# Self-attention loop of a two-layer decoder: VectorE takes maxima ahead of copies and row sums

## The chip, the core and the metric

The kernel runs on one core of a Trainium2 chip. The metric is the device time of one execution in microseconds. An engine takes its instructions in the order in which they were written for it; engines are tied to each other by semaphores alone. TensorE (PE) multiplies and transposes, VectorE (DVE), ScalarE (ACT) and GpSimd (POOL) do the rest, SyncE (SP) starts the transfers.

## What is computed

Two post-norm decoder layers on x (2 x 256 rows of 512). Each sublayer ends in `x = layernorm(x + sublayer(x))`. The change lies in one of the six sublayers, the self-attention of the second layer, with 32 heads of 16 and an ALiBi bias:

```python
qkv = hidden_states @ w_attn + b_attn
...
scores = jnp.einsum('bqhd,bkhd->bhqk', q, k) * SCALE
...
scores = jnp.where(causal[None, None], scores + bias[None], -jnp.inf)
attn = jax.nn.softmax(scores, axis=-1)
out = jnp.einsum('bhqk,bkhd->bqhd', attn, v).reshape(B, S, HIDDEN)
return out @ w_proj + b_proj
```

The sublayer behind it is a cross-attention on ctx_4096 (2 x 512 rows) with 8 key and value heads of 128. Its key and value projections don't depend on the self-attention, and the kernel computes them in the same loop.

## The kernel before

Everything is written out engine by engine in one block; no scheduler decides an order. The self-attention is a loop of 8 iterations i (the first and the last are written out, the middle six are a hardware loop of three times two). An iteration takes 4 heads and one 128-row tile of the context, in 8 units u. A unit is one head for one of the two batches: e = u // 4 names the pair of heads, u % 2 the batch. Beside each unit stand the products of the context projection as filler for TensorE.

What happens to a unit u, engine by engine:

- TensorE, `scores(u)` (L1714, L1715): 128 x 384 scores into bank 1 + u % 2.
- DVE, `maxima(u)` (L1274): for both row blocks, scores plus bias, negated, into `rowp[:, u % 2]`, and the row minimum into `nrm`.
- ScalarE, `exponentials(u)` (L796): two exponentials over `rowp`, in place, with the row sums into `zsum`.
- DVE, `two_parts(u)` (L1236, L1238): `rowp` into two float16 parts `phl`, a high one and the rest.
- TensorE, `transpose_probs(u)` (L1684), in TensorE's unit u + 2: six transposes into bank 3 + u % 2.
- `transposed_out(u)` copies them into `ptb`: for even u on DVE (L1243), for odd u on ScalarE (L784).
- TensorE, `probs_values(u)` (L1699), also in its unit u + 2: products with the values into bank 5.
- When the four units of a pair of heads are through, DVE's `rows_sum` (L1248) adds the three value parts out of bank 5 into `orow`, and `rows_out` (L1255, L1257, L1260) takes the reciprocal of the row sums and writes the scaled rows into `ao`.

TensorE's order in its unit u is `transpose_probs(u - 2)`, `scores(u)`, half of one context product (six matmuls, L1548 to L1550), `probs_values(u - 2)`, and in six of the eight units four more transposes: of the stacked queries and keys of the pair of heads to come (L1674, units 0, 1, 5, 6) or of normalised context keys (L1740, units 4, 7). `probs_values(u)` waits for the copy of its unit, and the first of a pair of heads also for the `rows_sum` of the pair before.

DVE also normalises the context keys: `key_sum` in units 2 and 4 (L1281, L1284), then a power on GpSimd, then `key_rows` in units 3 and 5 (L1290), for which TensorE's context products of units 4 and 6 wait (`k_row`). ScalarE's other work in the loop is copies out of PSUM: stacked queries and keys (L775, L778, L779), keys and values of the context (L809, L817), their squares (L803).

Before the change DVE does in its unit u: `rows_sum` (unit 6, and in unit 2 that of the iteration before), `two_parts(u - 1)`, in even units `transposed_out(u - 2)`, `maxima(u)`, then `key_sum` or `rows_out` or `key_rows`.

Of the kernel before, what the change touches and what calls it, by code (L numbers as in the profile page):

```python
# [41 lines left out]
def decoder_kernel(nc, x, ctx, ctxT, amask, w0T, m0T, qs, wfT, fbias, centT, asg,  # L42
                   waT, ba, wpT, bp, wqT, wkT, wvT, woT, nw, wbT, bb, raT, br, lb, const, out):
    with ExitStack() as st:
# [957 lines left out]
        def _(dve):  # L1002
# [227 lines left out]
            def two_parts(i, u):  # L1230

                dve.wait_ge(ex_done, i * 16 + 2 * u + 2)
                if not (isinstance(i, int) and i * 8 + u < 2):
                    dve.wait_ge(pt_psum, i * 8 + (u - 1))
                r = rowp[:, u % 2, :]
                dve.tensor_scalar(phl[:, u % 2, 0, :], r, PSCALE, None, ALU.mult).then_inc(ph_high, 1)  # L1236
                dve.wait_ge(ph_high, i * 8 + u + 1)
                dve.scalar_tensor_tensor(phl[:, u % 2, 1, :], r, PSCALE, phl[:, u % 2, 0, :], ALU.mult,  # L1238
                                         ALU.subtract).then_inc(phl_ready, 1)

            def transposed_out(i, u):
                dve.wait_ge(pt_psum, i * 8 + u + 1)
                dve.tensor_copy(ptb[:, 0, :], bank16f[3][:, 0:2 * KQ]).then_inc(pt_even, 1)  # L1243

            def rows_sum(i, e):

                dve.wait_ge(pv_done, i * 8 + 4 * e + 4)
                dve.tensor_reduce(orow[:].rearrange("p (a d) -> p a d", d=D1),  # L1248
                                  bank[5][:, 0:2 * T * 3 * D1].rearrange("p (a k d) -> p a d k", k=3, d=D1),
                                  AX_X, ALU.add).then_inc(pv_out, 1)  # L1250

            def rows_out(i, e):

                z = zsum[:, 8 * e:8 * e + 8]
                dve.tensor_scalar(zinv, z, PSCALE, None, ALU.mult).then_inc(o_sum, 1)  # L1255
                dve.wait_ge(o_sum, i * 4 + 2 * e + 1)
                dve.reciprocal(zinv, zinv).then_inc(o_sum, 1)  # L1257
                dve.wait_ge(pv_out, i * 2 + e + 1)
                dve.wait_ge(o_sum, i * 4 + 2 * e + 2)
                dve.tensor_tensor(ao[:, :, bass.ds(i * 4 * D1 + 2 * e * D1, 2 * D1)].rearrange("p t (h d) -> p t h d", d=D1),  # L1260
                                  orow[:].rearrange("p (t h d) -> p t h d", h=2, d=D1),
                                  zinv.rearrange("p (t h) -> p t h", h=2).unsqueeze(3).broadcast_to([P, T, 2, D1]),
                                  ALU.mult).then_inc(o_out, 1)

            def dve_body(i, first=False):
                def maxima(u):

                    dve.wait_ge(sc_done, i * 8 + u + 1)
                    if u % 2 == 0:
                        dve.wait_ge(bias_ready, i * 4 + u // 2 + 1)  # L1270
                    dve.sem_inc(dve_passed, 1)
                    for q in range(2):
                        cols = slice(0, P) if q == 0 else slice(P, KQ)
                        dve.tensor_tensor_reduce(rowp[:, u % 2, cols], bank[1 + u % 2][:, cols],  # L1274
                                                 bias[:, u // 2 % 2, cols], -1.0, 3e38, ALU.add, ALU.min,
                                                 nrm[:, 2 * (u % 2) + q:2 * (u % 2) + q + 1]).then_inc(mx_done, 1)

                def key_sum(h):
                    dve.wait_ge(k_square, i * 2 + h + 1)
                    s = kss[:, 4 * h:4 * h + 4]  # L1280
                    dve.tensor_reduce(s, yb[:, 1, :].rearrange("p (g d) -> p g d", d=HD), AX_X, ALU.add)\  # L1281
                        .then_inc(k_add, 1)
                    dve.wait_ge(k_add, i * 2 + h + 1)
                    dve.tensor_scalar(s, s, 1.0 / HD, LN_EPS, ALU.mult, ALU.add).then_inc(k_sum, 1)  # L1284

                def key_rows(h):
                    dve.wait_ge(k_power, i * 2 + h + 1)
                    if h or not first:
                        dve.wait_ge(b0_full, i * 6 + (5 if h else 2))
                    dve.tensor_tensor(yb[:, 0, :].rearrange("p (g d) -> p g d", d=HD),  # L1290
                                      bank[6 + h][:].rearrange("p (g d) -> p g d", d=HD),
                                      kpw[:, 4 * h:4 * h + 4].unsqueeze(2).broadcast_to([P, 4, HD]), ALU.mult)\
                        .then_inc(k_row, 1)

                for u in range(8):
                    if u == 6:
                        rows_sum(i, 0)
                    if u == 2 and not first:
                        rows_sum(i - 1, 1)
                    if u:  # L1300
                        two_parts(i, u - 1)
                    elif not first:
                        two_parts(i - 1, 7)
                    if u % 2 == 0 and u:
                        transposed_out(i, u - 2)
                    elif u == 0 and not first:
                        transposed_out(i - 1, 6)
                    maxima(u)
                    if u in (2, 4):
                        key_sum(u // 2 - 1)  # L1310
                    if u == 6:
                        rows_out(i, 0)
                    if u == 2 and not first:
                        rows_out(i - 1, 1)
                    if u in (3, 5):
                        key_rows(u // 2 - 1)

            dve_body(0, first=True)
            with dve.Fori(0, CT // 2 - 1) as j:
                dve_body(j * 2 + 1)  # L1320
                dve_body(j * 2 + 2)
# [710 lines left out]
```

## Time and profile before

| | before |
|---|---|
| median of 3 runs | 846.86 us (843.6 to 847.99) |
| the profiled execution, its own time | 842.45 us |
| its span, first to last instruction | 840.6 us |
| TensorE busy, matmuls (PE) | 745.4 us, 89% |
| TensorE busy, weight loads (PEld) | 621.3 us, 74% |
| DVE busy | 648.6 us, 77% |
| ScalarE busy | 474.6 us, 56% |
| GpSimd busy | 343.9 us, 41% |

The maxima of the loop start from 140.0 to 319.9 us into the span, and its last output rows are written at 326.9 us; the loop is a good fifth of the span. Times in the rows further down are microseconds from the start of the span; durations of TensorE's rows are modelled and overlap each other, so its starts say more than its ends.

### The profile page before, as it was taken

The numbers are of one execution on the slowest core, as the hardware profiler recorded it, in microseconds if no ns is written. First come the engines' busy times: TensorE is split into PE (matmuls) and PEld (weight loads), VectorE is DVE, ScalarE is ACT, GpSimd is POOL, SyncE is SP. The second block draws the span as 40 slices with busy tenths as digits, with TensorE's granted clock in tenths as the row PEclk, the third lists the DMA queues.
The fourth block names the chain that finished last, engine by engine and source line by source line (L and its number), as shares of the span: only waits on it lengthen the run. The fifth ranks groups of instructions, "written<-read, shape, count | busy, mean of one in ns | idle before, by whom it ended". The sixth has DMA issues, their size and how long they took to land.

```text
span 840.6 us, 14998 instructions
## 1 busy us (share of the span) xinstructions
PE 745.4 (89%) x4637; PEld 621.3 (74%) x4639; DVE 648.6 (77%) x1662; ACT 474.6 (56%) x1081; POOL 343.9 (41%) x332
## 2 busy tenths in 40 slices
PE   4629597999999997779999999999999999999876
PEld 3318486777777775557888888888888888887765
DVE  5987733888888884767887978878789788788665
ACT  2332143877877874357657656666666665666410
POOL 1559255555544542543334422434144332423231
PEclk9868698999999998899999999999999999999988
DMA  8602110000000012102011101110111101020001
GB/s 308 233 9 92 59 54 0 14 14 14 2 11 12 12 51 88 50 1 65 36 51 51 39 12 50 50 50 0 50 50 50 50 0 50 0 100 27 13 1 50
DMA packets 21828, 39.36 MB, mean 47 GB/s; under 512 B 1760, under 2 KB 6368, under 8 KB 21792
## 3 DMA queue, kind: packets, MB, share of 16 engines
q1 hardware_dynamic: 21792, 38.91, 13.4%
q8 instruction: 19, 0.31, 0.1%
q14 instruction: 17, 0.14, 0.1%
HBM read 37.86 MB, written 1.05 MB: 46 GB/s over the span
## 4 chain that ended last, share of the span: by engine, by line
PE 64%; DVE 16%; ACT 7%; issue 6%; POOL 1%; DVEq 0%; POOLq 0%; ACTq 0%
PE bank L1548 17%; PE bank L1550 16%; PE bank L1549 16%; PE bank L1846 6%; DVE ptl L1388 2%; PE bank L1674 2%; ACT rowp L796 1%; PE bank L1684 1%; DVE rowp L1274 1%; ACT wqh L870 1%; PE bank L1817 1%; PE bank L1699 1%; DVE px L1373 1%; ACT px L908 1%; PE bank L1740 1%
## 5 line engine op out<-in xcount | busy, mean ns | idle before, releaser
L908 ACT ACTIVATE px<-px,small 128x512 f32<-128x512 f32 x128 | 91.5, 716 | 122.0 <-DVE small L1373 122.0
L614 POOL TENSOR_TENSOR wol<-stg,woh 128x512 fp32r<-128x512 f32 x32 | 40.5, 1294 | 117.9 <-ACT woh L876 117.9
L1388 DVE TENSOR_TENSOR ptl<-bank,pth 128x512 fp32r<-128x512 f32 x128 | 82.2, 683 | 8.1 <-ACT pth L914 7.0
L1373 DVE CUSTOM_DVE_ANT_0 px<-bank,mk 128x512 f32<-128x512 f32 x128 | 82.7, 682 | 0.9 <-PE bank L1550 0.9
L629 POOL TENSOR_TENSOR small<-small,half 128x4 f32<-128x4 f32 x32 | 36.1, 1128 | 110.7 <-DVE small L1353 110.6
L1548 PE MATMUL bank<-ptl,vh 128*128 128x256 f32 x256 | 74.8, 292 | 3.8 <-issue 1.9
L796 ACT ACTIVATE rowp<-rowp,nrm 128x128 f32<-128x128 f32 (+1 forms) x128 | 57.1, 447 | 34.7 <-DVE nrm L1274 33.9
L1549 PE MATMUL bank<-pth,vl 128*128 128x256 f32 x256 | 72.2, 282 | 0.0
L1550 PE MATMUL bank<-pth,vh 128*128 128x256 f32 x256 | 72.2, 282 | 0.0
L1846 PE MATMUL bank<-cst,px 128*128 128x128 f32 x512 | 70.1, 277 | 2.3 <-DVE px L1382 2.2
L914 ACT ACTIVATE pth<-bank 128x512 fp32r<-128x512 f32 x128 | 69.5, 597 | 2.3 <-PE bank L1846 1.4
L1382 DVE TENSOR_SCALAR px<-px,small 128x512 f32<-128x512 f32 x128 | 62.7, 490 | 4.5
L1846 PEld LDWEIGHTS bank<-cst,px 128*128 128x128 f32 x512 | 57.3, 142 | 6.9 <-DVE px L1382 4.3
L1393 DVE TENSOR_TENSOR otl<-bank,oth 128x256 fp32r<-128x256 f32 x64 | 27.0, 421 | 41.4 <-ACT oth L919 41.0
L1548 PE MATMUL bank<-kl,qth 128*128 128x512 f32 x128 | 56.2, 439 | 0.0
L1548 PEld LDWEIGHTS bank<-ptl,vh 128*128 128x128 f32 x256 | 48.6, 190 | 7.5 <-issue 6.3
L1548 PE MATMUL bank<-wql,xth 128*128 128x512 f32 x128 | 51.9, 405 | 2.4 <-ACT yb L893 1.7
L603 POOL TENSOR_TENSOR wql<-stg,wqh 128x512 fp32r<-128x512 f32 x32 | 43.8, 1402 | 22.2 <-ACT wqh L870 22.2
L1548 PE MATMUL bank<-wol,oth 128*128 128x512 f32 x128 | 50.4, 394 | 1.6 <-DVE xr L1398 1.6
L1549 PE MATMUL bank<-wqh,xtl 128*128 128x512 f32 x128 | 51.3, 400 | 0.0
L1550 PE MATMUL bank<-wqh,xth 128*128 128x512 f32 x128 | 51.1, 399 | 0.0
L1550 PE MATMUL bank<-kh,qth 128*128 128x512 f32 x128 | 50.7, 396 | 0.0
(281 smaller groups left out, 2276.0 us busy)
## 6 DMA issues: line engine op xcount, KB each, us to landing
stg<-in_wqT SPq DMA_DIRECT2D x8, 1024.0 KB, 5.5
stg<-in_woT SPq DMA_DIRECT2D x8, 1024.0 KB, 5.0
waraw<-in_waT SPq DMA_DIRECT2D x1, 3072.0 KB, 15.6
ctxn<-in_ctx SPq DMA_DIRECT2D x2, 1024.0 KB, 14.4
ctr<-in_ctxT SPq DMA_DIRECT2D x8, 256.0 KB, 2.6
wkraw<-in_wkT SPq DMA_DIRECT2D x1, 2048.0 KB, 7.9
wvraw<-in_wvT SPq DMA_DIRECT2D x1, 2048.0 KB, 7.8
m<-in_m0T SPq DMA_DIRECT2D x1, 1024.0 KB, 5.6
```

The source lines that it names most:

```text
L603: pool.tensor_tensor(wql[:, c, :], stg[:, c, :], wqh[:, c, :].bitcast(F32), ALU.subtract)\
L614: pool.tensor_tensor(wol[:, j, :], stg[:, j, :], woh[:, j, :].bitcast(F32), ALU.subtract)\
L796: act.activation(r, r, ACT.Exp, scale=-1.0, bias=nrm[:, 2 * (u % 2) + q:2 * (u % 2) + q + 1], accum_out=zsum[:, z:z + 1]).then_inc(ex_done, 1)
L908: act.activation(px[k][:], px[k][:], ACT.Exp, scale=-1.0, bias=xmx[:, k:k + 1], accum_out=xz[:, k:k + 1]).then_inc(s_exp, 1)
L914: act.activation(pth[:, :, q * P:(q + 1) * P], bank[2 + q][:].rearrange("p (k q) -> p k q", q=P), ACT.Copy).then_inc(p_high, 1)
L1373: dve.tensor_tensor_reduce(px[k][:], bank[at_bank + q][:], mk[:, q, :], -1.0, 3e38, ALU.add, ALU.min, xmx[:, k:k + 1]).then_inc(s_max, 1)
L1382: dve.tensor_scalar(px[k][:], px[k][:], xzi[:, k:k + 1], None, ALU.mult).then_inc(p_norm, 1)
L1388: dve.tensor_tensor(ptl[:, :, cols], bank[2 + q][:].rearrange("p (k q) -> p k q", q=P), pth[:, :, cols].bitcast(F32), ALU.subtract).then_i ...
L1548: pe.matmul(into, lh, rl, start=first, stop=False)
L1549: pe.matmul(into, ll, rh, start=False, stop=False)
L1550: return pe.matmul(into, lh, rh, start=False, stop=last)
L1846: ins = pe.transpose(bank[2 + q][:, n * P:(n + 1) * P], px[k][:, n * P:(n + 1) * P], ident)
```

## The change

Only the order of calls in `dve_body` changes. In each unit `two_parts(u - 1)` and `maxima(u)` now come first. `rows_sum` (units 2 and 6) and `transposed_out` (even units) come behind `maxima(u)`, in this order. `rows_out` goes from units 2 and 6 to units 3 and 7, at their end, which in unit 3 is behind `key_rows`. No instruction is added or taken out, and the other engines' programs are the same.

```diff
                 for u in range(8):
+                    if u:
+                        two_parts(i, u - 1)
+                    elif not first:
+                        two_parts(i - 1, 7)
+                    maxima(u)
                     if u == 6:
                         rows_sum(i, 0)
                     if u == 2 and not first:
                         rows_sum(i - 1, 1)
-                    if u:
-                        two_parts(i, u - 1)
-                    elif not first:
-                        two_parts(i - 1, 7)
                     if u % 2 == 0 and u:
                         transposed_out(i, u - 2)
                     elif u == 0 and not first:
                         transposed_out(i - 1, 6)
-                    maxima(u)
                     if u in (2, 4):
                         key_sum(u // 2 - 1)
-                    if u == 6:
-                        rows_out(i, 0)
-                    if u == 2 and not first:
-                        rows_out(i - 1, 1)
                     if u in (3, 5):
                         key_rows(u // 2 - 1)
+                    if u == 7:
+                        rows_out(i, 0)
+                    if u == 3 and not first:
+                        rows_out(i - 1, 1)
```

DVE in unit 2 of a middle iteration, before (L1248 is `rows_sum`, L1236 and L1238 `two_parts(1)`, L1243 the copy `transposed_out(0)`, L1274 `maxima(2)`, L1279 the head of `key_sum`):

```order
L1248 TENSOR_REDUCE orow<-bank 128x128
L1232 REGISTER_ALU
L1236 TENSOR_SCALAR phl<-rowp 128x384
L1238 SCALAR_TENSOR_TENSOR phl<-rowp,phl 128x384
L1243 COPY ptb<-bank 128x768
L1268 REGISTER_ALU
L1270 REGISTER_ALU
L1274 ISA rowp,nrm<-bank,bias 128x128
L1274 ISA nrm 128x1
L1274 ISA rowp,nrm<-bank,bias 128x256
L1274 ISA nrm 128x1
L1279 ISA
```

and the same unit now:

```order
L1232 REGISTER_ALU
L1236 TENSOR_SCALAR phl<-rowp 128x384
L1238 SCALAR_TENSOR_TENSOR phl<-rowp,phl 128x384
L1268 REGISTER_ALU
L1270 REGISTER_ALU
L1274 ISA rowp,nrm<-bank,bias 128x128
L1274 ISA nrm 128x1
L1274 ISA rowp,nrm<-bank,bias 128x256
L1274 ISA nrm 128x1
L1248 TENSOR_REDUCE orow<-bank 128x128
L1243 COPY ptb<-bank 128x768
L1279 ISA
```

The row sum and the copy have moved from ahead of the maxima to behind them, the row sum first.

DVE from the end of `key_sum(0)` in unit 2 to `two_parts(2)` at the head of unit 3, before (L1284 ends `key_sum`, L1255 to L1260 are `rows_out` of the iteration before):

```order
L1284 TENSOR_SCALAR nrm<-nrm 128x4
L1255 TENSOR_SCALAR nrm<-nrm 128x8
L1256 ISA
L1257 RECIPROCAL nrm<-nrm 128x8
L1258 ISA
L1259 REGISTER_ALU
L1260 ISA
L1260 TENSOR_TENSOR ao<-orow,nrm 128x4x32
L1232 REGISTER_ALU
L1236 TENSOR_SCALAR phl<-rowp 128x384
```

and now, from `key_rows(0)` (L1289, L1290) at the end of unit 3 to `two_parts(3)` at the head of unit 4:

```order
L1289 ISA
L1290 TENSOR_TENSOR yb<-bank,nrm 128x512
L1255 TENSOR_SCALAR nrm<-nrm 128x8
L1256 ISA
L1257 RECIPROCAL nrm<-nrm 128x8
L1258 ISA
L1259 REGISTER_ALU
L1260 ISA
L1260 TENSOR_TENSOR ao<-orow,nrm 128x4x32
L1232 REGISTER_ALU
L1236 TENSOR_SCALAR phl<-rowp 128x384
```

`rows_out` stood between `key_sum(0)` and `two_parts(2)`, and stands now between `key_rows(0)` and `two_parts(3)`.

## Rows read from the trace of the kernel before

**Rows 1.** One stretch: length, busy PE, PEld, DVE, ACT, POOL (x instructions), PEclk, DMA.

```profile
208.00:231.00 23.00, 21.89 (x193) 17.43 (x191) 19.58 (x67) 17.91 (x50) 11.81 (x16) 1.00 0.04 12
```

**Rows 2.** PE in time, units 0 to 2: start, duration, line, [idle before <-releaser].

```profile
210.17 0.35 PE L1699 MATMUL bank<-v,ptb 128*128 x6
...
211.01 0.50 PE L1684 MATMUL bank<-idh,phl 128*128 128x128 f16 x6
...
211.46 0.33 PE L1715 MATMUL bank<-kza,qt 128*128 128x256 f32 x1
...
213.63 0.50 PE L1684 MATMUL bank<-idh,phl 128*128 128x128 f16 x6
...
215.64 0.32 PE L1699 MATMUL bank<-v,ptb 128*128 x6
```

**Rows 3.** DVE in time, units 2 to 4 of the same iteration.

```profile
213.35 0.56 DVE L1248 TENSOR_REDUCE orow<-bank 128x128 f32<-128x384 f32 x1 [0.40 <-PE bank L1699]
...
214.78 0.54 DVE L1243 COPY ptb<-bank 128x768 f16<-128x768 f16 x1
215.25 0.27 DVE L1274 CUSTOM_DVE_ANT_0 rowp<-bank,bias 128x128 f32<-128x128 f32 x1
...
215.80 0.67 DVE L1281 TENSOR_REDUCE nrm<-yb 128x4 f32<-128x512 f32 x1
...
216.58 0.17 DVE L1255 TENSOR_SCALAR nrm<-nrm 128x8 f32<-128x8 f32 x1
...
217.36 0.35 DVE L1236 TENSOR_SCALAR phl<-rowp 128x384 f16<-128x384 f32 x1
217.75 0.78 DVE L1238 SCALAR_TENSOR_TENSOR phl<-rowp,phl 128x384 f16<-128x384 f32 x1
218.45 0.28 DVE L1274 CUSTOM_DVE_ANT_0 rowp<-bank,bias 128x128 f32<-128x128 f32 x1
...
219.00 0.68 DVE L1290 TENSOR_TENSOR yb<-bank,nrm 128x512 f32<-128x512 f32 x1
219.79 0.51 DVE L1236 TENSOR_SCALAR phl<-rowp 128x384 f16<-128x384 f32 x1
220.33 0.56 DVE L1238 SCALAR_TENSOR_TENSOR phl<-rowp,phl 128x384 f16<-128x384 f32 x1
220.81 0.55 DVE L1243 COPY ptb<-bank 128x768 f16<-128x768 f16 x1
```

**Rows 4.** PE in time, units 4 to 7 of the same iteration.

```profile
218.58 0.51 PE L1684 MATMUL bank<-idh,phl 128*128 128x128 f16 x6 [0.46 <-DVE phl L1238]
...
219.74 0.50 PE L1548 MATMUL bank<-wvl,cth 128*128 128x512 f32 x1 [0.35 <-DVE yb L1290]
...
221.50 0.34 PE L1699 MATMUL bank<-v,ptb 128*128 x6
...
222.24 0.50 PE L1684 MATMUL bank<-idh,phl 128*128 128x128 f16 x6
...
224.89 0.50 PE L1684 MATMUL bank<-idh,phl 128*128 128x128 f16 x6
...
226.88 0.32 PE L1699 MATMUL bank<-v,ptb 128*128 x6
...
229.95 0.34 PE L1699 MATMUL bank<-v,ptb 128*128 x6 [0.20 <-ACT ptb L784]
```

**Rows 5.** DVE in time, units 0 and 1 of the same iteration.

```profile
209.46 0.55 DVE L1243 COPY ptb<-bank 128x768 f16<-128x768 f16 x1
209.93 0.28 DVE L1274 CUSTOM_DVE_ANT_0 rowp<-bank,bias 128x128 f32<-128x128 f32 x1
...
211.45 0.36 DVE L1236 TENSOR_SCALAR phl<-rowp 128x384 f16<-128x384 f32 x1 [0.89 <-ACT rowp L796]
```

**Rows 6.** ACT in time, the odd copy of unit 7.

```profile
229.00 0.81 ACT L784 ACTIVATE ptb<-bank 128x768 f16<-128x768 f16 x1
```

**Rows 7.** DVE in time, unit 2 of the first iteration.

```profile
147.24 0.29 DVE L1274 CUSTOM_DVE_ANT_0 rowp<-bank,bias 128x128 f32<-128x128 f32 x1 [0.28 <-issue]
```

## What the change should do to the time

> **What bounds the kernel now.** I read the busy times of one stretch first, then the instructions of DVE and of TensorE in order of time over one iteration of the self-attention loop, and last the two rows in which ScalarE hands over at the iteration's end. In the stretch from 208 to 231 us [rows 1], which is one iteration and a little more, no engine is idle for long: TensorE shows 21.89 of 23.00 us, DVE 19.58. So two things run close together: TensorE's own queue, and a ring between DVE and ScalarE (two_parts of unit u-1, maxima of unit u, exponentials of unit u on ScalarE, two_parts of unit u). The reader is to see where one of them waits for the other, since the change moves only DVE's part.
>
> I write T(u) for transpose_probs, S(u) for scores and PV(u) for probs_values, hi(u) for the first instruction of two_parts(u), and max(u) for the first of maxima(u). In unit u TensorE's order is T(u-2), S(u), six context products, PV(u-2). PV(u-2) needs the transposed probabilities copied out of PSUM: for even u by DVE (the copy, transposed_out), for odd u by ScalarE. From the start of a T to the PV of the same unit TensorE needs 2.01 us with no wait (213.63 to 215.64, [rows 2]); its scores end 0.78 us after T's start (211.01 to 211.46 + 0.33). Before the change DVE copies in the gap before max(u), while TensorE still has its context products ahead. That is why most PVs find their copy there. The exception is unit 4: T there waits 0.46 us for two_parts(2), the context products wait 0.35 us for key_rows, and PV(2) at 221.50 follows the copy that began at 220.81 [rows 3, 4].
>
> **What each moved instruction costs on DVE.** From a copy to the next instruction 0.47 us (209.46 to 209.93, [rows 5]). From max(u) to the next instruction that waits for nothing 0.55 us (215.25 to 215.80), rows_sum 0.56 us, of which the next one overlaps some 0.08 as it does a copy, so 0.48; key_sum 0.78 us (215.80 to 216.58) and about 0.10 until the next; rows_out 0.78 us (216.58 to 217.36), key_rows 0.68 us, so 0.60 to the next [rows 3]. From max(u) to hi(u), through the exponentials, 1.52 us (209.93 to 211.45, [rows 5]). A copy releases its PV 0.69 us after the copy's start (220.81 to 221.50, [rows 3, 4]). Nothing is added or removed: DVE's sum stays, and no DMA or other queue is moved past. What changes is who waits.
>
> **Part 1, the copy behind the maxima (units 0, 2, 4, 6).** max(u) moves 0.47 us forward. The copy moves back: it starts 0.55 us after max(u), so its PV can start 1.24 us after max(u) (0.55 + 0.69). Even if DVE is never behind, max(u) can't start before the scores end, 0.78 us after T; PV is then free at 0.78 + 1.24 = 2.02 us, just when TensorE gets there (2.01). Any lateness of DVE now goes straight into TensorE's queue, and with it into the next T and S.
>
> **Part 2, rows_sum behind the maxima and ahead of the copy (units 2 and 6).** It takes 0.48 us out of the ring before max(u) and puts it between max(u) and the copy: PV is free at 2.50 us at the earliest, so TensorE loses at least 0.49 us twice per iteration.
>
> **Part 3, rows_out one unit on, behind key_rows in unit 3 and behind the maxima in unit 7.** In unit 2 this makes room for the copy and rows_sum. In unit 3 it puts 0.78 us between key_rows and two_parts(3). The price is zero where the exponentials cover it: from max to hi 1.52 us pass anyway, and 0.55 + 0.60 + 0.78 = 1.93 us are now filled in unit 3, so about 0.4 us stick out there; in unit 7 0.55 + 0.78 fits.
>
> **One iteration, unit by unit**, in the times of the trace, from the same start:
> - Unit 0: max(0) at 209.46, where the copy stood [rows 5]; the copy at 210.01, PV at 210.70 instead of 210.17 [rows 2]: TensorE +0.53. hi(0) comes 0.47 earlier.
> - Unit 1: T at 211.54, scores end at 212.32. That early hi(0) gains nothing, since max(1) waits for these scores.
> - Unit 2: T at 213.63 + 0.53 = 214.16, scores end 214.94, max(2) about 215.0 (before 215.25). rows_sum 215.55, copy 216.03, key_sum 216.50, hi(2) 217.38, against 217.36 before. So the room that the moved rows are to make is used up. PV(0) starts at 216.72 against 215.64.
> - Unit 3: max(3) and key_rows where they were (218.45, 219.00), then rows_out, hi(3) at 219.00 + 0.60 + 0.78 = 220.38 against 219.79.
> - Unit 4: the wait of T goes, because TensorE itself comes later; the context products wait for key_rows as before. From hi(3) to the next instruction behind two_parts are 1.02 us (219.79 to 220.81), so max(4) stands at 221.40, the copy at 221.95, PV(2) at 222.64 against 221.50: TensorE +1.14.
> - Units 5 and 6: T of unit 5 and of unit 6 follow TensorE's own queue (222.24 and 224.89 before, [rows 4]), so 223.38 and 226.03; scores end 226.81, max(6) there, rows_sum 227.36, copy 227.84, PV(4) 228.53 against 226.88: +1.65.
> - Unit 7: ScalarE's two key copies wait for the transposes that stand behind PV(4), and its odd copy (229.00) and PV(5) (229.95, with ScalarE's copy named as what it waited for, [rows 4, 6]) stand behind those. All of this moves by the same 1.65, and so do exponentials(7) and two_parts(7) of the next unit 0, which thus begins in the same state.
>
> Two corrections lie on either side. The second half of two_parts(2) took 0.78 us against 0.56 of its kind; if it is not slowed there in the new order, unit 4 and all behind it are 0.22 earlier. And where DVE stands ready and waits for scores, max(u) doesn't follow at once: in the first iteration it stood 0.28 us [rows 7]; in units 1, 2, 6 and 7 that would now be paid, in part. I take +1.5 us per iteration between 1.2 and 1.9, near the worked one since the two go against each other.
>
> **The sum.** Six middle iterations at 1.5 are 9.0. The first has no rows_out and no copies of a predecessor, so only parts 1 and 2 in units 2 to 6, 0.8 as an estimate; the last has everything up to unit 6, 1.2 as an estimate. Together 11.0 us (bounds 9 and 14). Behind the loop nothing takes it back: the projection waits for the last rows_out. The profiled execution took 842.45 us (span 840.6), 4.4 below the median of the three runs, so 853.5 on its scale, and 846.86 + 11 = 857.9 on the median's; I say 857.5.
>
> **The rivals.**
> - Faster. The ring between DVE and ScalarE is what sets the pace, and it gets shorter by four copies and two rows_sum (4 x 0.47 + 2 x 0.48 = 2.84 us an iteration) wherever the exponentials cover them. TensorE then limits the gain: it shows 1.11 us of idle time in 23.00 [rows 1], so at most 8 x 1.11 = 8.9 us, 838. It decides on whether PV finds its copy by 2.01 us after T. Against it: rows_sum alone makes that 2.50 in two of eight units, and units 2 and 3 put 1.93 us and more behind a max. Chance 0.10.
> - By that rival's limit hangs how TensorE's spare time is read. The Trainium skill (Perfetto Trace Analysis, Identifying the Most-Contended Engine) calls the busy share of matmuls a poor measure of headroom, because they are pipelined, and takes the weight loads' share instead. By it the limit would be 8 x 5.57 = 44.6 us (23.00 - 17.43), far wider, though the chance would stay. The trace agrees that busy hides waits: PV(2) at 221.50 waited for its copy and its row names no idle time [rows 4].
> - No change. rows_out in unit 3 hides after all (the exponentials of unit 3 end late enough), PV(2) is late by 0.5 us only, and what unit 4 no longer waits (0.46 + 0.35 = 0.81 us, [rows 4]) pays for units 0 and 6. Then an iteration moves by -0.3 to +0.4, the whole by -2 to +3: 847. For it speaks that PV(2) and PV(5) are already late today; against it that TensorE is later by 0.5 in unit 0 already. Chance 0.16.
> - Much slower, by one mechanism: a late PV delays the scores, and the scores now gate max(u) directly, so the 0.28 us is paid in every such unit and each lateness returns in the next one; 2.2 us an iteration, 16 us, 863. It decides where scores are the last that max(u) waits for in more than half of the units. Chance 0.14. My forecast itself has 0.60.
>
> **How the numbers follow.** Differences within 0.5% (4.2 us) can't be told from no change here. Slower by more than that: 0.60 + 0.14 = 0.74; within: 0.16; faster: 0.10. The range leaves out the faster rival and a little at the top: 846 to 864.
>
> **What would show it.** In the trace after: PVs of units 0, 2, 4 and 6 each released by DVE's copy, which shows as TensorE waiting for ptb from L1243; DVE waiting for scores (bank, L1715) ahead of max in units 1, 2, 6 or 7, where now no such wait stands in the loop's middle; T's wait for two_parts(2) gone; hi(3) about 0.6 us later behind key_rows; an iteration some 1.5 us longer. It is wrong if the iteration does not get longer, or if PVs of even units start right behind their context products.

## The result and the profile after

| | before | after |
|---|---|---|
| median, in the same batch | 845.23 us (4 runs, 842.04 to 847.99) | 873.58 us (4 runs, 871.67 to 874.67) |
| ratio | | 1.0334, 95% interval 1.0289 to 1.038 |
| span of the profiled execution | 840.6 us | 871.2 us |
| one middle iteration of the loop, mean of six | 22.75 us | 27.68 us |

Slower, as forecast, but by 28 us where 11 were worked out, and outside the range. Nearly all of it lies in the loop: in the profiled executions it takes 217.4 us from the first maxima to the last output rows, 187.2 before; the unchanged part behind it takes 511.7 us, 513.4 before, and the one ahead of it 2.2 us more than before. Of the four runs of e2 further down, one took 968.1 us at a mean granted clock of 0.73 and is left out of the figure given there. The lengths of the iterations below are the distances from one odd copy of unit 7 (ScalarE, L784) to the next.

The profile page of the kernel after, its head and the row of DVE's maxima (line, engine, operation, count | busy us, mean ns | idle time before it and what ended it):

```profile
span 871.2 us, 14998 instructions
PE 757.7 (87%) x4637; PEld 628.8 (72%) x4639; DVE 655.7 (75%) x1662; ACT 475.7 (55%) x1081; POOL 342.9 (39%) x332
L1274 DVE CUSTOM_DVE_ANT_0 rowp<-bank,bias 128x128 f32<-128x128 f32 (+1 forms) x128 | 40.6, 354 | 33.8 <-PE bank L1715 33.7
```

The counts are those of before. DVE is busy 7 us more with the same instructions, so some became longer; TensorE is busy 12 us more, and the rows at its lower clock further down are longer too. DVE now stands 33.8 us ahead of the maxima, nearly all of it for scores (L1715); in the kernel before that is 8.1 us.

The view of waits of the kernel after, DVE and then TensorE, over 164 to 353 us, the middle iterations and the last (us in total, times, longest):

```profile
DVE rowp L1274 <- PE bank L1715: 24.2, 33, 2.1
...
PE bank L1699 <- DVE ptb L1243: 27.9, 28, 2.5
```

and TensorE's same wait in the kernel before, over 160 to 320 us:

```profile
PE bank L1699 <- DVE ptb L1243: 1.4, 2, 1.2
```

TensorE waits for DVE's copy ahead of probs_values, and DVE waits for TensorE's scores ahead of the maxima. The ring that ran between DVE and ScalarE now runs through TensorE's queue as well.

TensorE in order of time, one iteration of the kernel after, its units 0 to 7 (start, duration, line, [idle before <-releaser]); it answers to [rows 2, 4], and times compare if 193.29 here is set on 208.14 there (the transposes T(6) of unit 0):

```profile
193.29 0.50 PE L1684 MATMUL bank<-idh,phl 128*128 128x128 f16 x6
...
196.01 0.35 PE L1699 MATMUL bank<-v,ptb 128*128 x6 [0.55 <-DVE ptb L1243]
...
199.96 0.33 PE L1715 MATMUL bank<-kzb,qt 128*128 128x256 f32 x1
...
202.29 0.50 PE L1699 MATMUL bank<-v,ptb 128*128 x6 [0.61 <-DVE ptb L1243]
...
204.94 0.50 PE L1684 MATMUL bank<-idh,phl 128*128 128x128 f16 x6
...
205.56 0.39 PE L1548 MATMUL bank<-wvl,cth 128*128 128x512 f32 x1
...
209.50 0.35 PE L1699 MATMUL bank<-v,ptb 128*128 x6 [2.39 <-DVE ptb L1243]
...
215.75 0.34 PE L1699 MATMUL bank<-v,ptb 128*128 x6 [0.64 <-DVE ptb L1243]
```

PV waits for DVE's copy in units 0, 2, 4 and 6, 4.19 us together, and 2.39 of that in unit 4 alone. DVE in order of time in the same iteration, units 2 to 4, which answers to [rows 3]:

```profile
200.57 0.29 DVE L1274 CUSTOM_DVE_ANT_0 rowp<-bank,bias 128x128 f32<-128x128 f32 x1 [0.27 <-PE bank L1715]
...
201.13 0.55 DVE L1248 TENSOR_REDUCE orow<-bank 128x128 f32<-128x384 f32 x1
201.60 0.55 DVE L1243 COPY ptb<-bank 128x768 f16<-128x768 f16 x1
...
202.95 0.36 DVE L1236 TENSOR_SCALAR phl<-rowp 128x384 f16<-128x384 f32 x1
...
203.82 0.28 DVE L1274 CUSTOM_DVE_ANT_0 rowp<-bank,bias 128x128 f32<-128x128 f32 x1
...
204.98 0.50 DVE L1255 TENSOR_SCALAR nrm<-nrm 128x8 f32<-128x8 f32 x1
205.51 0.20 DVE L1257 RECIPROCAL nrm<-nrm 128x8 f32<-128x8 f32 x1
205.94 0.45 DVE L1260 TENSOR_TENSOR ao<-orow,nrm 128x128 f32 x1 [0.22 <-DVE nrm L1257]
206.31 1.44 DVE L1236 TENSOR_SCALAR phl<-rowp 128x384 f16<-128x384 f32 x1
207.78 0.56 DVE L1238 SCALAR_TENSOR_TENSOR phl<-rowp,phl 128x384 f16<-128x384 f32 x1
208.26 0.28 DVE L1274 CUSTOM_DVE_ANT_0 rowp<-bank,bias 128x128 f32<-128x128 f32 x1
208.81 0.55 DVE L1243 COPY ptb<-bank 128x768 f16<-128x768 f16 x1
```

hi(3), the first half of two_parts(3), takes 1.44 us for work that takes 0.36 at the head of unit 3 (202.95). The scaling ahead of it (L1255) takes 0.50 where [rows 3] has 0.17. GpSimd in the same stretch of the kernel after:

```profile
204.72 0.74 POOL L544 TENSOR_TENSOR sk<-kr,sk 128x256 fp32r<-128x256 f32 x1 [0.19 <-POOL sk L541]
205.41 0.83 POOL L560 TENSOR_TENSOR bias<-cst 128x384 f32<-128x384 f32 x1
206.25 1.28 POOL L477 TENSOR_TENSOR ctl<-ctr,cth 128x512 fp32r<-128x512 f32 x1
```

A product for the stacked keys (L544) and the bias product of the next head (L560) lie beside rows_out, the subtraction for the next context tile (`context_low`, L477) lies beside hi(3), and hi(3) ends 0.22 us after the subtraction does.

Stretches of the kernel after: first three of its iterations, then two pieces at unit 4 of the second of these (columns as in [rows 1]):

```profile
191.60:218.00 26.40, 21.96 (x186) 17.20 (x185) 21.00 (x67) 18.00 (x50) 11.66 (x16) 1.00 0.04 11
218.00:245.80 27.80, 23.40 (x186) 18.38 (x185) 21.02 (x67) 18.06 (x49) 11.64 (x16) 0.94 0.03 9
...
273.50:302.50 29.00, 24.60 (x185) 19.22 (x185) 20.98 (x67) 18.03 (x49) 11.60 (x16) 0.88 0.03 9
232.80:235.20 2.40, 0.52 (x3) 0.09 (x1) 2.37 (x7) 0.28 (x1) 1.07 (x1) 1.00 0.00 0
235.20:239.60 4.40, 3.76 (x22) 3.41 (x23) 3.27 (x12) 2.85 (x9) 1.42 (x2) 0.61 0.00 0
```

The mean granted clock is 1.00 in the first iteration, 0.94 and 0.88 in the others, and these are longer by 1.4 and 2.6 us. The first piece holds the last 0.52 us of TensorE's work ahead of its wait at unit 4 and most of that wait; the second begins with the last 0.64 us of the wait, and over its 4.40 us the clock is 0.61 in the mean. TensorE in time in that place shows the wait, 2.52 us, and the two levels:

```profile
235.84 0.34 PE L1699 MATMUL bank<-v,ptb 128*128 x6 [2.52 <-DVE ptb L1243]
...
238.11 0.63 PE L1548 MATMUL bank<-wvl,cth 128*128 128x512 f32 x1
238.53 0.63 PE L1549 MATMUL bank<-wvh,ctl 128*128 128x512 f32 x1
...
239.71 0.39 PE L1549 MATMUL bank<-wvh,ctl 128*128 128x512 f32 x1
239.93 0.40 PE L1550 MATMUL bank<-wvh,cth 128*128 128x512 f32 x1
```

One product of 512 columns follows the other after 0.42 us (238.11 to 238.53) at the lower level, 1.2 GHz, and after 0.22 us (239.71 to 239.93) at 2.4 GHz. Such a fall stands in five of the six middle iterations, in one of them twice as long, each within 1.2 us of the end of the wait at unit 4; these five waits take 2.44 to 2.52 us, that of the iteration without a fall 2.39. In the middle iterations of before the clock stays at 1.00, as in [rows 1].

### The profile page after: what moved, and what is told of

Its sections match the earlier page's. It is cut to its first block, busy times and chain, and to the rows that moved or that the text cites. A ratio compares the mean times of both kernels' runs of the same rounds, so it can differ in the third digit from the quotient of the medians.

```text
span 871.2 us, 14998 instructions
## 1 busy us (share of the span) xinstructions
PE 757.7 (87%) x4637; PEld 628.8 (72%) x4639; DVE 655.7 (75%) x1662; ACT 475.7 (55%) x1081; POOL 342.9 (39%) x332
## 4 chain that ended last, share of the span: by engine, by line
PE 59%; DVE 19%; issue 8%; ACT 7%; POOL 1%; DVEq 0%; ACTq 0%; POOLq 0%
PE bank L1548 15%; PE bank L1550 14%; PE bank L1549 14%; PE bank L1846 6%; PE bank L1674 2%; DVE ptl L1388 2%; DVE rowp L1274 2%; DVE phl L1236 2%; PE bank L1684 2%; DVE ptb L1243 2%; PE bank L1699 2%; DVE px L1373 1%; ACT px L908 1%; ACT wqh L870 1%; ACT rowp L796 1%
## 5 line engine op out<-in xcount | busy, mean ns | idle before, releaser
L1274 DVE CUSTOM_DVE_ANT_0 rowp<-bank,bias 128x128 f32<-128x128 f32 (+1 forms) x128 | 40.6, 354 | 33.8 <-PE bank L1715 33.7
L1699 PEld LDWEIGHTS bank<-v,ptb 128*128 128x128 f16 x384 | 15.1, 98 | 55.7 <-issue 46.3
```

## The experiments

Each was timed beside the kernel before on the same chip; medians of before lay between 844.5 and 844.9 us.

**e1_copies: part 1 alone.** On the kernel before, the copies of even units go behind the maxima.

```diff
+                    maxima(u)
                     if u % 2 == 0 and u:
                         transposed_out(i, u - 2)
                     elif u == 0 and not first:
                         transposed_out(i - 1, 6)
-                    maxima(u)
```

> Part 1 alone: in even units the copy stands behind the maxima; rows_sum and rows_out stay where they were. Theory 'late copy' (the cost is that probs_values finds its copy late and TensorE's queue holds back the next scores): probs_values of units 0, 2, 4, 6 wait for DVE's copy about 0.5 us each, partly given back by earlier maxima; 0.6 to 1.2 us an iteration, 5 to 10 us over the kernel before, more if the granted clock falls. Theory 'shared moment' (the cost comes from two_parts(3) falling beside GpSimd's subtraction for ctl, where it took 1.43 us): two_parts(3) stays where it was, near 0.51 us, and the time within 3 us of the kernel before.

Measured: 855.43 us, 1.0138 [1.011, 1.0166], 10.9 us; an iteration takes 24.34 us, 1.6 more. TensorE in time, PV of units 0, 2 and 4:

```profile
215.29 0.35 PE L1699 MATMUL bank<-v,ptb 128*128 x6 [0.53 <-DVE ptb L1243]
...
221.16 0.36 PE L1699 MATMUL bank<-v,ptb 128*128 x6 [0.21 <-DVE ptb L1243]
...
227.20 0.34 PE L1699 MATMUL bank<-v,ptb 128*128 x6 [0.67 <-DVE ptb L1243]
```

The wait in unit 0 is the 0.53 us that the prediction worked out for it. The copies alone cost what was forecast for the whole change.

**e2_rowsum: part 2 alone.** rows_sum goes behind the maxima; the copy stays ahead of them.

```diff
-                    if u == 6:
-                        rows_sum(i, 0)
-                    if u == 2 and not first:
-                        rows_sum(i - 1, 1)
...
                     maxima(u)
+                    if u == 6:
+                        rows_sum(i, 0)
+                    if u == 2 and not first:
+                        rows_sum(i - 1, 1)
```

> Part 2 alone: rows_sum behind the maxima, the copy stays ahead of them. 'Late copy': the copy comes no later than before, rows_sum's 0.48 us leaves the ring ahead of the maxima and is covered in unit 6, not in unit 2; within 3 us of the kernel before, rather faster. But probs_values(0) and (4) wait for rows_sum through the bank it frees: if that bites, up to 0.5 us twice an iteration, 8 us slower. 'Shared moment': same as before, within 3 us.

Measured: 854.2 us, 1.012 [1.0086, 1.0154], 9.7 us; an iteration takes 24.16 us, 1.4 more. TensorE in time, PV of unit 2:

```profile
222.47 0.36 PE L1699 MATMUL bank<-v,ptb 128*128 x6 [0.79 <-DVE orow L1248]
```

Here PV doesn't wait for the copy but for the row sum itself, which has to empty bank 5 first. In the changed kernel that release lies ahead of the copy's and hides behind it, so the prices of e1 and e2 don't add up.

**e3_rowsout: part 3 alone.** rows_out goes to the end of units 3 and 7.

```diff
-                    if u == 6:
-                        rows_out(i, 0)
-                    if u == 2 and not first:
-                        rows_out(i - 1, 1)
                     if u in (3, 5):
                         key_rows(u // 2 - 1)
+                    if u == 7:
+                        rows_out(i, 0)
+                    if u == 3 and not first:
+                        rows_out(i - 1, 1)
```

> Part 3 alone: rows_out behind key_rows in unit 3 and behind the maxima in unit 7. 'Late copy': two_parts(2), maxima(3) and key_rows come up to 0.78 us earlier, TensorE's waits of 0.46 and 0.35 us in unit 4 go, two_parts(3) starts no later than before; 0.4 to 1 us an iteration gained, 3 to 8 us faster. 'Shared moment': two_parts(3) falls beside GpSimd's subtraction and takes about 1.4 us, 0.9 more than before, in six iterations: 5 us slower or, with the gain above, about the same.

Measured: 853.1 us, 1.012 [1.0087, 1.0154], 8.6 us, about 1.1 us an iteration. The group of hi by tile in e3 (min/median/max ns):

```profile
L1236 DVE TENSOR_SCALAR phl<-rowp x64: 346/360/1428, 143.7 to 330.9; 128x384 f16<-128x384 f32 x64
```

The 1.43 us hi(3) is there without the other parts: it comes with the place of rows_out. The loss is larger than either of the two theories had it; e5 and e6 take it apart.

**e4_ctl_late and e6_ctl_only: GpSimd's subtraction later.** The same edit, in e4 on the changed kernel, in e6 on the kernel before: GpSimd takes the power for key_rows ahead of the subtraction, so that this no longer lies beside unit 3.

```diff
                 head_bias(i * 4 + 3, 1)
-                if not last:
-                    context_low(i + 1, 1 - odd)
                 key_power(i, 1)
                 if not last:
+                    context_low(i + 1, 1 - odd)
                     head_bias(i * 4 + 4, 0)
```

> The changed kernel, and GpSimd does its subtraction for ctl behind the second key power of the iteration instead of ahead of it, so that it does not run beside two_parts(3). 'Late copy': only the 1.08 us of two_parts(3) goes (six iterations, 6.5 us), and maybe a drop of the clock with it; 860 to 867 us. 'Shared moment': most of the 28 us goes; below 855 us.

> The kernel before with the subtraction for ctl alone moved behind the second key power, the control for the two runs that move it. two_parts(3) there takes 0.51 us beside the bias product, not beside ctl, so nothing should change: within 2 us of the kernel before. If the move itself is worth something, the gains seen with it are not all contention; then 3 us or more faster.

Measured: e4 860.99 us, 1.0195 [1.0178, 1.0212], an iteration 25.36 us, hi(3) 0.35 us and no fall of the clock in the middle iterations. e6 848.5 us, 1.0046 [1.0021, 1.0072], where no change was expected. DVE and GpSimd in e6, in the order of the two engines:

```profile
206.04 0.99 DVE L1235 TENSOR_SCALAR phl<-rowp 128x384 f16<-128x384 f32 x1
...
206.00 0.82 POOL L560 TENSOR_TENSOR bias<-cst 128x384 f32<-128x384 f32 x1
```

The edit moves the contention to two_parts(5): hi(5) now stands beside the next head's bias product and ends 0.21 us after it. It takes 0.99 us where 0.35 stood, and an iteration 23.37 us, 0.62 more than before; the whole is 3.7 us slower. In e4 hi(5) takes 0.84 us in the same place (209.34), so as an estimate e4 too lies some 3.7 us above what the changed kernel would take without this.

**e5_rowsout_ctl: part 3 with the subtraction late.** e3 with the edit above; the diff is that of e3 and

```diff
-                if not last:
-                    context_low(i + 1, 1 - odd)
                 key_power(i, 1)
                 if not last:
+                    context_low(i + 1, 1 - odd)
```

> Part 3 alone (rows_out in units 3 and 7), and GpSimd's subtraction for ctl behind the second key power, so that two_parts(3) does not run beside it. If the loss of part 3 alone (23.8 us an iteration against 22.7) is the 1.43 us of two_parts(3) and nothing else, an iteration comes to 22.7 us or a little under, and the time to within 4 us of the kernel before, 838 to 848 us. If the longer queue behind key_rows costs by itself (1.93 us filled against 1.52 covered), 23 us and more stay, above 848 us.

Measured: 848.79 us, 1.0049 [1.0021, 1.0078], which is e6 and 0.3 us; hi(3) 0.35 us. By the bounds above, more than 848 us would be the price of the longer queue; but e6, which has the edit on GpSimd alone, stands at 848.5. With the subtraction elsewhere part 3 costs nothing. So of its 8.6 us some 8 were contention, and the 0.4 us an iteration that were to "stick out" are not to be seen (23.45 us an iteration, 23.37 in e6).

**e7_copies_pvlate and e10_pv_even: TensorE's queue.** Both are e1 with probs_values behind the four key transposes of its unit instead of ahead of them; in e7 in all units, in e10 in even units alone. The diff of e10 on e1:

```diff
                     context_half(u // 2, (2, 3) if u % 2 else (0, 1))
-                    if u >= 2:
-                        probs_values(i, u - 2)
-                    elif not first:
-                        probs_values(i - 1, u + 6)
+                    if u % 2:
+                        if u >= 2:
+                            probs_values(i, u - 2)
+                        elif not first:
+                            probs_values(i - 1, u + 6)
...
                         transpose_keys(1)
+                    if u % 2 == 0:
+                        if u >= 2:
+                            probs_values(i, u - 2)
+                        elif not first:
+                            probs_values(i - 1, u + 6)
```

In e7 the four lines that are taken out stand behind `transpose_keys(1)` without a condition.

> Part 1 alone (copies behind the maxima, measured at 1.6 us an iteration), and on TensorE probs_values behind the four transposes that six of the units carry, so that the copy has 0.49 us more cover in units 0, 4, 5, 6 and 7. 'Late copy': the waits of probs_values in units 0 and 6 (0.6 and 0.3 us) go, that of unit 4 shrinks by 0.5, unit 2 stays (no transposes there); 0.8 to 1.4 us an iteration back, 845 to 849 us. If the cost of part 1 lies in DVE's own ring, moving work on TensorE gives nothing back: 853 to 858 us.

> Part 1 alone again (copies behind the maxima), and probs_values behind the four transposes in units 0, 4 and 6 only, so that rows_sum, which waits for the probs_values of unit 1, is not held up as it was with all units moved. 'Late copy': the waits of probs_values of 0.6, 0.8 and 0.3 us in these units shrink by up to 0.49 each; about 1.0 of the 1.6 us an iteration comes back, 23.3 us an iteration, 846 to 850 us. If part 1 costs through DVE's ring and not through TensorE's queue: 853 us or more.

Measured: e7 853.34 us, 1.0107 [1.0069, 1.0145], which lies where DVE's own ring was to put it. The view of waits of e7 over 162 to 328 us gives another reason:

```profile
DVE orow L1248 <- PE bank L1699: 10.4, 13, 1.2
```

DVE's row sum waits up to 1.2 us for the later PV(7), and the copy for PV(0) stands behind it on DVE. e10, in which PV(7) stays where it was, measured 845.52 us, 0.9999 [0.9973, 1.0026], an iteration 22.94 us. TensorE in time in e10, PV of units 2 and 4 and of unit 0 of the next iteration:

```profile
218.95 0.36 PE L1699 MATMUL bank<-v,ptb 128*128 x6 [0.21 <-DVE ptb L1243]
224.99 0.34 PE L1699 MATMUL bank<-v,ptb 128*128 x6 [0.23 <-DVE ptb L1243]
...
236.52 0.34 PE L1699 MATMUL bank<-v,ptb 128*128 x6 [0.43 <-DVE ptb L1243]
```

With other work ahead of probs_values the late copy is nearly free, 0.2 of its 1.6 us an iteration: part 1's price was that TensorE's queue stood behind PV. It is no gain either, so the shorter way to the maxima is worth nothing here. What the later PVs would do in these units without part 1 was not measured; in units 4 and 7, in f3 below, they gain nothing.

**e9_filler: the clock.** The changed kernel with six more products in unit 4, in the place where TensorE waits; nothing reads them.

```diff
                     context_half(u // 2, (2, 3) if u % 2 else (0, 1))
+                    if u == 4:
+                        pe.wait_ge(b0_free, i * 6 + 4)
+                        for _ in range(6):
+                            pe.matmul(bank[0][:], cth[odd][:, 0, :], wkh[:, 0, 0:D], start=True, stop=True)
```

> The changed kernel, with six more matmuls of 512 columns on TensorE in unit 4, into a bank that is written afresh afterwards, in the time in which probs_values(2) waits for its copy (2.5 us). Their 1.4 us fit into that wait. If the granted clock falls in the loop because TensorE stands idle there, it stays at its upper level and an iteration is 26.4 us, as in the one iteration without a fall: 864 to 868 us. If the falls have another cause, nothing changes, 872 to 875 us, or the added work costs and it is slower still.

Measured: 864.48 us, 1.0224 [1.0181, 1.0268], 9.1 us less than the changed kernel with more work in it. Two of its iterations:

```profile
194.00:220.30 26.30, 23.15 (x190) 18.03 (x190) 20.83 (x67) 17.98 (x50) 11.66 (x15) 1.00 0.04 12
...
272.90:299.20 26.30, 23.27 (x193) 18.36 (x192) 21.06 (x67) 18.00 (x51) 11.67 (x15) 1.00 0.03 8
```

The granted clock is 1.00 in all middle iterations, and each takes what the one without a fall takes in the changed kernel (26.40 in the windows above). The six products take 1.53 us of the wait (206.67), and 1.09 to 1.17 us of it are left.

**f1_inverse_early, f2_inverse_early_out3, f3_inverse_pv47: a better order.** If rows_out matters by where it stands, its scaling and reciprocal (new `rows_inverse`), which need only ScalarE's row sums, can go where DVE waits anyway: behind the maxima of unit 0. f1 does that for the second pair of heads on the kernel before; f2 also puts the remaining product at the end of unit 3; f3 is f1 with probs_values behind the key transposes in units 4 and 7.

```diff
                     maxima(u)
+                    if u == 0 and not first:
+                        rows_inverse(i - 1, 1)
...
                     if u == 2 and not first:
-                        rows_out(i - 1, 1)
+                        rows_out(i - 1, 1, inverse=False)
```

In f2 the last two lines read instead

```diff
-                    if u == 2 and not first:
-                        rows_out(i - 1, 1)
                     if u in (3, 5):
                         key_rows(u // 2 - 1)
+                    if u == 3 and not first:
+                        rows_out(i - 1, 1, inverse=False)
```

and f3 adds to f1

```diff
-                    if u >= 2:
-                        probs_values(i, u - 2)
-                    elif not first:
-                        probs_values(i - 1, u + 6)
+                    if u not in (4, 7):
+                        if u >= 2:
+                            probs_values(i, u - 2)
+                        elif not first:
+                            probs_values(i - 1, u + 6)
...
+                    if u in (4, 7):
+                        probs_values(i, u - 2)
```

> The kernel before, and of rows_out for the second pair of heads only the scaling and the reciprocal of the row sums stand earlier: behind the maxima of unit 0, where DVE stands idle 0.89 us for the exponentials. Nothing comes between two_parts and the maxima, and no copy moves. two_parts(2), maxima(3) and key_rows come about 0.5 us earlier; the waits of 0.46 and 0.35 us in unit 4 shrink. If what DVE does between maxima(2) and maxima(4) sets the iteration's length: 0.3 to 0.5 us an iteration, 2 to 4 us faster. If not: no change, within 1.5 us.

> As the run before, and the product of rows_out (0.29 us) stands behind key_rows in unit 3, as in the changed kernel. Another 0.2 us earlier for two_parts(2); but two_parts(3) comes nearer to GpSimd's subtraction for ctl. If it stays ahead of it: 3 to 6 us faster than the kernel before; if it meets it, 1.4 us for two_parts(3) and 4 us slower.

> The kernel before with the early reciprocal (0.5% faster by itself, with probs_values(2) late by 0.7 us in unit 4 and probs_values(5) by 0.36 in unit 7), and probs_values behind the four transposes in units 4 and 7. 'Late copy': the transposes fill up to 0.49 and 0.3 us of these two waits, so 0.5 to 0.8 us an iteration, 4 to 6 us, come on top: 833 to 838 us, 0.8 to 1.3% faster than the kernel before. If these waits overlap with DVE's ring, which ends later anyway, no more than the 4 us of the early reciprocal: 839 to 842 us.

Measured: f1 840.75 us, 0.9951 [0.9926, 0.9975], 4.1 us faster than before; f2 847.42 us, 1.0033 [1.001, 1.0057]; f3 840.65 us, 0.996 [0.9936, 0.9983]. DVE and then GpSimd in f1:

```profile
212.35 0.17 DVE L1255 TENSOR_SCALAR nrm<-nrm 128x8 f32<-128x8 f32 x1
...
213.32 0.36 DVE L1236 TENSOR_SCALAR phl<-rowp 128x384 f16<-128x384 f32 x1 [0.56 <-ACT rowp L796]
...
221.14 0.91 DVE L1236 TENSOR_SCALAR phl<-rowp 128x384 f16<-128x384 f32 x1
...
221.01 0.83 POOL L560 TENSOR_TENSOR bias<-cst 128x384 f32<-128x384 f32 x1
222.19 1.59 POOL L477 TENSOR_TENSOR ctl<-ctr,cth 128x512 fp32r<-128x512 f32 x1 [0.35 <-ACT cth L733]
```

The two instructions fill a wait for ScalarE that still has 0.56 us left behind them. f1 wins although hi(3) takes 0.91 us beside the bias product. In the profiled executions its loop is 1.9 us shorter (185.3 against 187.2) and a middle iteration 0.16 (22.60 against 22.75), less than the 0.3 to 0.5 expected; where the rest of the 4.1 us comes from, the traces don't show. f2, which moves the product to unit 3, gives the gain back: there hi(3) takes 0.98 us (199.18) beside the bias product and lo(3), the second half of two_parts(3), 1.51 instead of 0.56 (200.19) beside the subtraction. f3 is no better than f1, so the late PVs of units 4 and 7 were no limit any more.

## Why the prediction was right in its direction and wrong in its size

**Where the 28.35 us come from.** A middle iteration is 4.93 us longer (27.68 less 22.75). Of these, 1.43 are the clock (27.68 less the 26.25 of e9). Contention with GpSimd is 1.51 as an estimate: 0.89 from e9 to e4 (26.25 less 25.36), and the 0.62 that the edit of e4 costs by itself in e6. What is left, 1.99, is the order itself, where 1.5 were worked out; it still holds what GpSimd slows in e4 too, as the product of rows_out (0.45 us at 203.56, 0.29 in the kernel before). Over six iterations that is 8.6, 9.1 and 11.9 us; the medians of the whole kernel give 9.1, 7.2 and 12. The first and the last iteration, put at 2.0 us together, came to 0.6 (30.2 for the loop less 29.6 for the six).

**Part 1, held.** "PV is free 1.24 us after max(u)": max(4) stands at 208.26 and PV(2) at 209.50, 1.24. The wait in unit 0 is 0.55 us here and 0.53 in e1, with +0.53 worked out. e10 shows the reason: with other work put ahead of PV the price is nearly gone.

**Part 2, about right.** PV(0) in unit 2 waits 0.61 us; the bound was "at least 0.49", the working by units gives about 0.55. e2 shows a second way to lose it, through bank 5, that the prediction didn't name.

**Units 1 and 2, a term too small.** DVE waits for scores as foreseen, but max(2) was put 0.06 us behind the scores' end. They end at 199.96 + 0.33 = 200.29 and max(2) starts at 200.57, 0.28 us later. That is the figure of the second correction, but by luck: the idle 0.28 us of [rows 7] end with "issue", and the scores of that unit had ended at 146.65, 0.59 us before the maxima. hi(2) starts 9.66 us into the iteration (202.95 less 193.29), worked out were 9.24 (217.38 less 208.14). Of the 0.42 between, 0.22 are this term; 0.20 were there already at the head of unit 2, where T starts at 6.22 (199.51) instead of 6.02.

**Unit 4, the step that failed.** "From hi(3) to the next instruction behind two_parts are 1.02 us, so max(4) stands at 221.40", 13.26 into the iteration. It stands at 14.97 (208.26). Of the 1.71 us between, hi(2) brings the 0.42 above; from hi(2) to max(3) 0.22 are won (202.95 to 203.82, 0.87, where [rows 3] has 1.09), as the first of the two corrections had it; rows_out takes 1.33 (204.98 to 206.31) where 0.78 stood, and hi(3) to max(4) 1.95 (206.31 to 208.26) where 1.02 stood. That is 1.68; the rest is 0.01 from max(3) to key_rows and rounding. Durations from the old place were taken along to the new one, and there GpSimd is at work. The warning was in the rows: hi(3) with 0.51 and lo(2), the second half of two_parts(2), with 0.78 [rows 3] were longer than the same instructions elsewhere, and the prediction used both without asking what made them so. GpSimd in the kernel before shows it:

```profile
217.72 0.40 POOL L541 CAST sk<-kr 128x256 fp32r x1
...
219.25 0.83 POOL L560 TENSOR_TENSOR bias<-cst 128x384 f32<-128x384 f32 x1
```

lo(2) ends 0.41 us after the first (218.53 and 218.12), hi(3) 0.22 us after the second (220.30 and 220.08). PV(2) so came at 16.21 instead of 14.50, and PV(4) at 22.46 instead of 20.39.

**Unit 4's waits.** T's wait for two_parts(2) went, as said. The context products' wait for key_rows, which was to stay "as before", went too: the row at 205.56 names none.

**The clock, not in the sum at all.** The working let TensorE stand at unit 4 and counted this as waiting time alone. In the trace it stands 2.39 to 2.52 us there, and in five of six iterations it then works at half its clock, which costs a further 1.43 us an iteration in the mean. e9 shows that it is that idle time: more work in it, and 9 us less. It hangs on the contention, too: in e4 the PV in that place waits 1.28 to 1.43 us, and the clock does not fall.

**The rivals.** The point on which "much slower" was to decide, scores last for more than half of the units, was reached: 33 waits in 164 to 353 us, where some 55 units stand. It had the second smallest chance. Its 16 us are nearer to the whole than 11, though not to the order's own 12; neither it nor the forecast had the clock or the contention, which make up nearly all of the miss. "No change" needed rows_out to hide in unit 3: in e5, with GpSimd elsewhere, it does, but in the changed kernel it doesn't. "Faster" falls with e10: with the price taken away, a ring shorter by four copies brings nothing.

## What to carry to other kernels

When an instruction is moved, look at what the other engines do in its new place, and take its duration from a row that has the same neighbours; a duration well above the same form's median is a sign that somebody shares its path. Before work goes from ahead of a critical step to behind it, ask who waits for the moved work and what stands in that engine's queue behind the wait: either something else can be put ahead of the wait (e10) or the move is paid in full. Work that only fills time goes best where its engine already waits for another one and nobody waits for it (f1), and where TensorE has to stand for a while, its clock belongs into the sum.

## What the runs showed of the hardware

**VectorE beside GpSimd.** hi, float32 to float16 from SBUF to SBUF, takes 0.36 us alone. Where it began while an elementwise instruction of GpSimd with 384 or 512 columns ran, and was slowed, it ended about 0.2 us after that one did, whether it had begun 0.04 or 0.54 us behind it: 0.22 behind the subtraction in the kernel after (206.25 + 1.28, and 206.31 + 1.44), 0.21 behind the bias product in e6 (206.00 + 0.82, and 206.04 + 0.99), 0.21 in f1 (221.01 + 0.83, and 221.14 + 0.91), 0.22 in the kernel before (219.25 + 0.83, and 219.79 + 0.51). GpSimd's instruction that had begun first kept its time: 1.28 for the subtraction, whose median in the kernel before is 1.29. That looks like standing still rather than sharing, though no run was made to separate the two. The Trainium skill (GPSIMD Engine Reference, Specifications) says that GpSimd shares its SBUF interfaces with VectorE and that instructions of VectorE in a two-port mode or with two SBUF inputs contend with it. The trace agrees for lo, which has two SBUF inputs (`rowp` and `phl`) and takes 0.78 us beside GpSimd at 217.75 where 0.56 is its time; hi has one, and no row shows in which mode it runs. Its price here is up to 1.08 us for an instruction of 0.36. GpSimd pays too when VectorE was first, as far as two rows tell: the subtraction that started in f1 while lo(3) ran took 1.59 us instead of 1.28, and the bias product that started 0.04 us behind a hi in the kernel before (230.71 and 230.75) took 1.01 instead of 0.83.

**TensorE's clock.** In the changed kernel the granted clock fell to its lower level, 1.2 GHz, within 1.2 us of the end of a wait of 2.44 to 2.52 us, in five of six middle iterations; in the one shown it was 0.61 in the mean over 4.4 us. No such fall stands in the middle iterations of before. Six products that nothing reads, put into that time, made the kernel 9.1 us faster.

**The hand-over from TensorE to VectorE.** From the end of the scores to the maxima, where VectorE stood ready, 0.28 us passed in unit 2 of the iteration shown, and 0.19 in its unit 1 (197.30 + 0.34, and 197.83). In a ring that goes through three engines several times an iteration, this is a term of the sum and no rounding.
